# Moving the rest of an output layer and of a product ahead in the tail of a two-layer kernel

## The diff under test

All four groups of the second feed-forward's output layer are now computed between steps of the first state chain, ahead of `b_y(1, (0,))`; before, two of them stood there and two behind `b_ab(1, 1)`. VectorE's residual addition is made once over the whole bank instead of twice over half of it. The first half of P times W (8 of 16 systems) now stands behind `b_ab(1, 1)` and ahead of the second chain, in PSUM banks 6 and 7 instead of 2 and 3; the other half is in the first four steps of the chain, where it all took the first eight. `b_mo` moves from step 9 to step 6, the first two reads of the state from steps 10 and 11 to steps 8 and 10. The second group's W is copied out of PSUM by VectorE instead of ScalarE. (The lists of semaphore names, which lose two entries, are left out.)

```diff
@@ -395,7 +393,7 @@
             return 7 if s else 6
 
         def PW_bank(s):
-            return 2
+            return 6
 
 
         def gam_bank(s):
@@ -898,13 +896,6 @@
                         r = slice(q * SUB, (q + 1) * SUB)
                         ins = act.activation(Tx[r, half, q * SUB:(q + 1) * SUB], Zc[r, 1, half, :], ACT.Copy)
                     ins.then_inc(S(f"Tx{c}_spread"), 1)
-
-
-            def b_w(s, halves=(0, 1)):
-                for x in halves:
-                    c = "ab"[x]
-                    half = slice(x * GH // 2, (x + 1) * GH // 2)
-                    cp(s, Wv[:, half, :].rearrange("p g j -> p (g j)"), bank(x), f"Wv{c}_ready", f"W{c}_done")
 
 
             def b_mo(s):
@@ -998,7 +989,6 @@
                 l_spread((0,))
                 f_keys(1, (0,))
                 l_spread((1,))
-                b_w(1)
                 spread(1, Px[:, :, :], Pc_of(1), "Px_ready", "Pc_ready")
                 b_maps(1)
                 b_values_out(1)
@@ -1301,12 +1291,12 @@
 
 
             def b_ffn_out(s, g):
-                wait(1, "h3_ready" if g < 2 else "Pc_ready")
+                wait(1, "h3_ready")
                 for t in range(FT):
                     ins = pe.matmul(bank(ffn_bank(s))[:, g * P:(g + 1) * P], hT[:, t, g * P:(g + 1) * P], w2T[:, t, :],
                                     start=(t == 0), stop=(t == FT - 1))
-                if g % 2:
-                    ins.then_inc(S("ffn_out" if g == CH - 1 else "ffna_out"), 1)
+                if g == CH - 1:
+                    ins.then_inc(S("ffn_out"), 1)
 
 
             def f_keys(s, those=(1, 0)):
@@ -1328,7 +1318,7 @@
                 elif s == 0:
                     wait_small(s, "kT_ready", "tok2_copied")
                 elif x:
-                    wait_small(s, "qT_ready", "acca_ready")
+                    wait_small(s, "qT_ready", "acc_ready")
                     wait(0, f"St{CH * NB}_ready")
                 else:
                     wait_small(s, "kT_ready", "gam_ready", "ctl1_raw")
@@ -1427,7 +1417,7 @@
 
 
             def b_ms(s, g, blocks=range(NB)):
-                wait_small(s, "MoT_ready", "acc_ready")
+                wait_small(s, "MoT_ready", "Ov_ready")
                 last = g * NB + blocks[-1] if s else CH * NB
                 if last:
                     wait(s, f"St{last}_ready")
@@ -1518,7 +1508,9 @@
                 b_state(0, 9)
                 b_ffn_out(1, 1)
                 b_state(0, 10)
+                b_ffn_out(1, 2)
                 b_state(0, 11)
+                b_ffn_out(1, 3)
                 b_y(1, (0,))
                 b_state(0, 12)
                 f_tokens(1, (0,))
@@ -1533,17 +1525,16 @@
                 f_kk(1, range(H1), 1)
                 b_w(1, 1, (1,))
                 b_ab(1, 1)
-                b_ffn_out(1, 2)
-                b_ffn_out(1, 3)
+                b_pw(1, range(GH // 2))
                 for n in range(CH * NB - 1):
                     b_state(1, n)
-                    if n < GH // 2:
-                        b_pw(1, (2 * n, 2 * n + 1))
-                    if n == 9:
+                    if n < GH // 4:
+                        b_pw(1, (GH // 2 + 2 * n, GH // 2 + 2 * n + 1))
+                    if n == 6:
                         b_mo(1)
+                    if n == 8:
+                        b_ms(1, 0)
                     if n == 10:
-                        b_ms(1, 0)
-                    if n == 11:
                         b_ms(1, 1)
                     if n == 12:
                         b_ms(1, 2)
@@ -1925,11 +1916,9 @@
                     v.tensor_copy(tok[:, i, :, :].rearrange("p g d -> p (g d)"), bank(token_bank(s, i))).then_inc(S(f"tok{i}_copied"), 1)
 
 
-            def b_residual(s, p, x):
-                wait(s, ("ffna_out", "ffn_out")[x])
-                tiles = slice(2 * x, 2 * x + 2)
-                v.tensor_tensor(acc[:, p, tiles, :], XS[:, s, tiles, :], bank(ffn_bank(s)).rearrange("p (g d) -> p g d", g=CH)[:, tiles, :],
-                                ALU.add).then_inc(S(("acca_ready", "acc_ready")[x]), 1)
+            def b_residual(s, p):
+                wait(s, "ffn_out")
+                v.tensor_tensor(acc[:, p, :, :], XS[:, s, :, :], bank(ffn_bank(s)).rearrange("p (g d) -> p g d", g=CH), ALU.add).then_inc(S("acc_ready"), 1)
 
 
             def refine(y, x, t, names, s, last):
@@ -2287,7 +2276,7 @@
             solve_turn(1)
             f_silu(1, (0,))
             b_state(0, (11,))
-            b_residual(1, 1, 0)
+            b_residual(1, 1)
             b_state(0, (12,))
             l_query_sums()
             b_state(0, (13,))
@@ -2297,15 +2286,14 @@
             b_state(0, (15,))
             b_join(1, (1,))
             f_gam_t(1)
+            b_w(1, (0,))
             l_query_kk()
+            b_w(1, (1,))
             b_maps(1, 1)
-            b_state(1, (0, 1, 2))
-            b_residual(1, 1, 1)
-            b_state(1, (3, 4))
             b_pw(1, 1, (0,))
-            b_state(1, (5, 6, 7))
+            b_state(1, (0, 1, 2, 3, 4))
             b_pw(1, 1, (1,))
-            b_state(1, (8, 9, 10, 11, 12))
+            b_state(1, (5, 6, 7, 8, 9, 10, 11, 12))
             b_read(0)
             b_state(1, (13, 14))
             b_read_sums(0)
```

More of the change, by code:

```diff
@@ L64, in build @@
             "Pc_ready", "Px_ready", "gam_t_ready", "qT_ready", "qn_turned", "Ov_ready", "Mo_turned", "MoT_ready",
-            "ffna_out", "ffn_out", "acca_ready", "acc_ready", "acc2_ready", "bias_ready", "gated_bias",
+            "ffn_out", "acc_ready", "acc2_ready", "bias_ready", "gated_bias",
         }
@@ L101, in build @@
             "decayed": ["Rv_ready", "Qd_ready"],
-            "residual": ["acca_ready", "acc_ready"],
-            "output_layer": ["ffna_out", "ffn_out"],
             "betas_ready": ["bm_ready", "ogr_ready"],
```

## The program it belongs to

```python
# second layer, attention: x is the layer-normed input
def step(state, inp):
    qt, kt, vt, at, bt, ot = inp
    old = jnp.einsum('bhvk,bhk->bhv', state, kt)
    erase = jnp.einsum('bhv,bhk->bhvk', old, kt)
    write = jnp.einsum('bhv,bhk->bhvk', vt, kt)
    state = a4 * (state - b4 * erase) + b4 * write
    read = jnp.einsum('bhvk,bhk->bhv', state, qt)
    read = _rmsnorm(read).reshape(B, D)
    out = ot * (read @ W_out + b_out) * ramp
    return (state, out)
final_state, outs = jax.lax.scan(step, state0, xs)
# second layer, feed-forward: the "output layer" is the product with bw2
h = jax.nn.gelu(jnp.einsum('bsd,hd->bsh', x, bw1) + b1, approximate=False)
out = jnp.einsum('bsh,dh->bsd', h, bw2) + b2
# end
x = x + attention(xn) + feed_forward(xn)
```

## The kernel as it stood

| what | value |
|---|---|
| time, median of 3 runs | 312.85 us (309.89, 312.85, 326.4) |
| the profiled execution's own time | 308.34 us |
| its span, slowest core (core 1) | 306.6 us |
| spans of all cores | 299.0 to 306.6 us |
| TensorE busy | 257.0 us (84%) |
| VectorE busy | 194.3 us (63%) |
| ScalarE busy | 142.6 us (47%) |
| GpSimd busy | 64.9 us (21%) |

### Profiler output for the unedited kernel

How to read it: one execution, slowest core, us unless ns; L and a number is a source line. 1 busy time by engine, 2 the same in 40 slices (tenths; PEclk the granted TensorE clock), 3 DMA queues, 4 the chain that set the end, 5 groups by cost and what they waited for, 6 DMA issues and landing times.

```text
span 306.6 us, 6579 instructions; the slowest of 8 cores (299.0 to 306.6 us)
## 1 busy us (share of the span) xinstructions
PE 257.0 (84%) x2597; PEld 181.0 (59%) x2597; DVE 194.3 (63%) x453; ACT 142.6 (47%) x327; POOL 64.9 (21%) x69
## 2 busy tenths in 40 slices
PE   0499779899888899998999999977984989798864
PEld 0245446465455575675677766666782455698843
DVE  3615666865753575779764689998383788553444
ACT  1223643546454465567455344466152078536231
POOL 1300130001694000756130000040043000620600
PEclk9999989999999999999999999998998699699985
DMA  4855000000000000000000000000000000000001
GB/s 105 191 74 174 0 3 0 0 2 2 0 0 2 0 4 0 2 0 2 0 3 2 3 2 1 2 0 2 0 0 2 4 1 0 2 0 4 3 2 34
DMA packets 9550, 4.84 MB, mean 16 GB/s; under 512 B 5168, under 2 KB 9136, under 8 KB 9520
## 3 DMA queue, kind: packets, MB, share of 16 engines
q1 hardware_dynamic: 9520, 4.42, 6.3%
HBM read 4.15 MB, written 0.26 MB: 14 GB/s over the span
## 4 chain that ended last, share of the span: by engine, by line
PE 59%; DVE 24%; ACT 9%; issue 5%; DMA 1%; POOL 0%; SPq 0%; ACTq 0%; DVEq 0%
PE ps_all L1603 9%; PE ps_all L1623 8%; PE ps_all L1350 8%; PE ps_all L1586 7%; PE ps_all L1184 6%; DVE terms L2124 3%; DVE nb L2221 3%; PE ps_all L1237 3%; DVE Tt L2128 2%; ACT PT L1039 2%; PE ps_all L1654 2%; ACT Pbuf L1048 2%; PE ps_all L1426 2%; PE ps_all L1136 2%; PE ps_all L1610 2%
## 5 line engine op out<-in xcount | busy, mean ns | idle before, releaser
L2221 DVE TENSOR_REDUCE nb<-ps_all 128x1 f32<-128x128 f32 (+7 forms) x64 | 45.3, 750 | 21.5 <-PE ps_all L1610 21.3
L1039 ACT ACTIVATE PT<-ps_all 128x384 f32<-128x384 f32 (+3 forms) x48 | 21.9, 489 | 57.1 <-PE ps_all L1586 57.1
L1048 ACT ACTIVATE Pbuf<-ps_all,nb 128x128 f32<-128x128 f32 (+7 forms) x64 | 46.9, 743 | 1.8 <-DVE nb L2221 1.7
L1623 PE MATMUL ps_all<-PT,V 128*64 128x128 f32 x576 | 38.5, 277 | 10.7 <-ACT PT L1039 10.4
L1586 PE MATMUL ps_all<-ident,Pbuf 128*128 128x128 f32 x288 | 43.9, 279 | 2.8 <-ACT Pbuf L1048 1.4
L1623 PEld LDWEIGHTS ps_all<-PT,V 128*64 128x64 f32 x576 | 31.4, 136 | 18.4 <-issue 17.4
L2106 DVE COPY PT<-ps_all 128x384 f32<-128x384 f32 (+3 forms) x48 | 25.2, 552 | 24.5 <-PE ps_all L1586 24.1
L1603 PE MATMUL ps_all<-K,Qp 64*128 64x512 f32 (+3 forms) x192 | 40.2, 523 | 0.1
L1586 PEld LDWEIGHTS ps_all<-ident,Pbuf 128*128 128x128 f32 x288 | 31.1, 140 | 8.8 <-issue 4.8
L1603 PEld LDWEIGHTS ps_all<-K,Qp 64*128 64x128 f32 x192 | 16.1, 188 | 14.6 <-issue 13.6
L1426 PEld LDWEIGHTS ps_all<-St,Qp 128*128 128x128 f32 x62 | 9.9, 193 | 8.3 <-DVE St L2053 5.7
(11 more groups left out here) (260 smaller groups left out, 455.6 us busy)
## 6 DMA issues: line engine op xcount, KB each, us to landing
taps<-taps_dram SPq DMA_DIRECT2D x1, 768.0 KB, 4.9
X<-in_L_attn_tokens_dram SPq DMA_DIRECT2D x2, 256.0 KB, 3.6
hT<-in_L_ffn_w_dram SPq DMA_DIRECT2D x2, 256.0 KB, 5.8
kqT<-in_L_attn_wv_dram SPq DMA_DIRECT2D x1, 256.0 KB, 4.9
wq_sb<-in_L_attn_wq_dram SPq DMA_DIRECT2D x1, 256.0 KB, 4.8
wk_sb<-in_L_attn_wk_dram SPq DMA_DIRECT2D x1, 256.0 KB, 6.0
wo_sb<-in_L_attn_wo_dram SPq DMA_DIRECT2D x1, 256.0 KB, 6.3
Tt<-unit_dram SPq DMA_DIRECT2D x1, 256.0 KB, 10.3
```

The costliest lines, as they stand in the source:

```text
L1039: act.activation(turned_weights(p, 1)[:, first * P:last * P], turn_bank(part)[:, 0:(last - first) * P], ACT.Copy).then_inc(S("PTb_copied"), 1)
L1048: act.activation(weights_of(p, hh)[:, 0:W], heads_banks(p, hh)[:, 0:W], ACT.Exp, bias=nb[:, u:u + 1], accum_out=rs[:, u:u + 1]).then_inc(S ...
L1623: ins = pe.matmul(bank(5)[64 * hh:64 * hh + 64, pair * P:(pair + 1) * P], V[:, j, (2 * pair + hh) * E:(2 * pair + hh + 1) * E], turned_wei ...
L2221: v.tensor_reduce(nb[:, u:u + 1], heads_banks(p, hh)[:, 0:W], AX.X, ALU.max, negate=True).then_inc(S("max_ready"), 1)
```

## On the chip

Faster: a run takes 0.7% less time than it did.

The changed kernel takes 305.68 us (median of 20 runs, 304.12 to 309.72) against 308.68 us for the kernel before; the ratio is 0.993 with a 95% interval of 0.9907 to 0.9953, a gain of 0.7%, some 2.2 us; the two medians lie 3.0 us apart. The profiled execution took 306.03 us, its slowest core (now core 4) 304.2 us.

What follows compares the result with a forecast made beforehand. The slowest core's end was taken as a chain handed between VectorE, TensorE and ScalarE. Gains of 2.7 us (wait) and 0.6 us (second chain) sum to 3.3 us, from 310.4 us to 307.0 us, range 303.5 to 312.0.

Steps and rivals of the forecast that it cites:

- 2.7 us for the wait: Wait before the first product with the inverse: filling it keeps the clock up, worth 7.13 - 4.41 = 2.7 us on the slowest core.
- 0.6 us for the second chain: Second state chain: earlier products with P take the second Mo subtraction (0.42 us) and a 0.51 us TensorE wait off it.
- copying W on VectorE costs about nothing: W's copy moved to VectorE: costs under 0.1 us; ScalarE's earlier spread of P gives about as much back.
- with or without: Second chain: most products with P are free, as a step lasts about 0.69 us with or without them.
- the way to a slower result: Remaining gap and thinned second chain both lower the clock: eleven steps at 0.2 us more, about 314.5 us; chance slower 0.04.

## Review

### Why the forecast was right about the wait and wrong about the chain

The forecast was 307.0 us (303.5 to 312.0), 3.3 us less than before; measured were 305.68 us and a ratio of 0.993 (0.9907 to 0.9953), some 2.2 us less by the ratio and 3.0 us by the medians. Of the two terms of the sum, 2.7 us for the wait and 0.6 us for the second chain, the first came and the second did not.

**The main cause.** The change gains because TensorE no longer stands still for 1.87 us before the first product with the last inverse. On two of eight cores that wait was followed by a granted clock of 0.50, the 1.2 GHz level, and these cores took 17.44 and 17.58 us from that product to the maps where the other six took 14.71 or 14.72 us; the two were the slowest cores of the profiled execution, 306.6 and 304.9 us. With the output layer in the wait 0.48 us of it is left, and all eight cores take 14.80 or 14.81 us. Two runs show that it is the filling and not the moving of work: the kernel before with unread products in that wait and nothing moved took 0.9914 of the time (0.9876 to 0.9953), about as much less as the whole change; and the changed kernel with the wait emptied took 309.6 us beside 306.3 us, with three cores back at 16.29 to 17.73 us.

**Right: the clock's loss, 2.7 us on a core that has it.** The forecast took it from the difference between two cores in the same stage, 7.13 against 4.41 us. On core 1 the stage to the maps lost 17.44 - 14.71 = 2.73 us, and in the changed kernel no core has the loss. With the wait emptied again, the cores that had it lost between 1.5 us (16.29 us) and 2.9 us (17.73 us) against 14.81 us.

**Right: copying W on VectorE costs about nothing.** The stretch to the maps is 0.1 us longer (14.71 to 14.81 us), and the next one, in which ScalarE's spread of P no longer stands before its copy of the maps, 0.1 us shorter (4.39 to 4.30 us).

**Wrong: 0.6 us from the second chain.** The forecast held that earlier products take two waits off the chain and that a step takes 0.69 us with or without products beside it. The waits went: on core 0 two steps of 0.88 and 1.21 us lost 0.19 and 0.52 us of excess over 0.69 us, 0.71 us in all. But with the products in the first four steps, TensorE has less to do in the later ones, and its clock fell to 0.50 inside the chain, so that the last two to five state products of a core took 0.64 us. In the kernel before it had stayed at 1.00 to the end on two cores and had fallen only for the last state product, on one core for part of the one before, on six. At the low clock the steps take 0.92 us: on core 0 three went from 0.69 to 0.92 us and one from 0.90 to 0.97 us, 0.76 us given back beside the 0.71 us. The chain's mean over the cores is 11.37 us against 11.38 us. So "with or without" was the step that failed: the products were free and also kept the clock. With unread products in those later steps that hold nothing else, the clock stays at 1.00, the chain takes 10.51 or 10.52 us on every core and the kernel 304.2 us beside 306.3 us. The forecast had named the falling clock of the thinned chain as the way to a slower result, but only for the case in which the wait's clock was lost too; it came without that, on the last steps alone, where eleven steps had been reckoned. That way's 314.5 us was also reckoned from 312.85 us, while the forecast started from 310.4 us; from there it would have been 312.0 us.

**What the sum left out.** A gain of one core counts only until another core is the slowest. The cores reach the end of the last inverse between 258.8 and 263.8 us in the kernel before, and 258.2 and 264.2 us in the changed one; core 4 of the changed kernel, with 304.2 us the slowest, has a short tail (40.04 us from there on) and is last because it came there last. On the six cores that had kept their clock, the same tail took 40.18 to 40.30 us before and 39.6 to 40.5 us on the changed kernel's cores: on the whole they gained nothing. That this spread keeps a gain below 3.3 us is read from these spans and was not tried by itself.

A part of the spread can be read in the traces, and the change does not touch it. On cores 4 and 7 of the changed kernel, the two slowest, TensorE stands still for 2.51 and 2.48 us ahead of the last 16 of the 128 small products of the second group's keys (`f_kk`), ended by nothing that the profile names. From the first group's product with its inverse to the second's these cores take 52.3 and 52.5 us, the four cores without such a pause 49.1 to 49.3 us. TensorE on core 4, then on core 0:

```profile
...
233.68 1.14 PE L1329 MATMUL ps_all<-kqT 32*32 32x32 f32 x112 [0.73 <-issue]
237.33 0.36 PE L1329 MATMUL ps_all<-kqT 32*32 32x32 f32 x16 [2.51 <-issue]
...
```

```profile
...
233.91 1.28 PE L1329 MATMUL ps_all<-kqT 32*32 32x32 f32 x128 [0.73 <-issue]
...
```

The pause goes with a block of 16 KB on the DMA queue that carries instructions: on core 4 it ran from 234.62 to 235.73 us, behind the start of these products, on core 0 from 229.85 to 230.79 us, well ahead of it. In all eight profiled executions, 64 cores in all, the block ended at least 0.67 us behind the start of the products on the 37 with the pause, and at least 1.08 us ahead of it on the 27 without. That the late block causes the pause is not shown by a run of its own.

### What to carry to other kernels

A hole in TensorE's work costs more than its own length if the clock falls behind it: compare cores of one execution at the same instruction, since a core that lost its clock can set the time for all; then look at what these cores have in common further ahead. When work moves out of a latency-bound chain, look at what it did there besides being done: filler that seems free may hold the clock, and unread products in the holes tell in one run whether it does. Filler belongs only where the step has room; in steps that were already shared it gave back what the clock had gained (11.45 against 10.51 us).

### What the runs showed of the hardware

- The same wait of 1.87 us at the same instruction lowered the clock on two of eight cores and left it at 1.00 on six; with the wait emptied again it was three of eight (in another run of that kernel four). The Trainium skill, page "TensorE: Matmul & The Clock Gate", section "What's actually happening", says that the monitor that gates the clock runs freely and is not started with the kernel; the trace agrees in so far as identical instruction streams fare differently from core to core.
- Which cores lose the clock at that wait is not mere chance. In the three executions with the empty wait (the kernel before, and the changed kernel with the wait emptied, twice) all nine cores that lost it had been held up by a pause of 0.86 to 2.51 us among the products of the keys, 26 or 27 us earlier; of the 15 that kept it, 13 had no such pause. With unread products in the wait of the kernel before, seven of eight cores had the pause and none lost the clock. Why a core that was held up loses the clock more readily stays open.
- No long idle time is needed for the fall: in the second chain of the changed kernel, ahead of the fall at 290 to 291 us, the timeline has waits of 0.28 us between state products, TensorE being busy 1.03 of 1.60 us and then 1.71 of 2.00 us at a granted clock of 1.00; behind that it was 0.77 and then 0.50. The Trainium skill, page "TensorE: Matmul & The Clock Gate", section "A second HAM failure mode: psum-queue depth-cycling", tells of short idle times between groups of matmuls that are frequent enough for the clock to swing; the trace agrees as to the fall, and shows no rise again inside the chain.
- At the low clock a state product of the chain took 0.64 us instead of 0.41 us, and a step 0.92 us instead of 0.69 us.
